# Layer 0 scores: four matmuls of 128 rows against six matmuls of 64 rows on two row halves

**Profile.** The page is one execution under the profiler, slowest core; times in us unless marked ns, Lnnn a source line. Parts: engine busy times, 40 slices in busy tenths (PEclk is TensorE's granted clock), DMA queues, the critical chain, the costliest instruction groups (busy, mean ns, idle before and its releaser), DMA issues.

```text
span 436.9 us, 7326 instructions; the slowest of 8 cores (426.2 to 436.9 us)
## 1 busy us (share of the span) xinstructions
PE 400.8 (92%) x2638; PEld 355.9 (81%) x2638; DVE 335.1 (77%) x527; ACT 272.2 (62%) x454; POOL 247.8 (57%) x145
## 2 busy tenths in 40 slices
PE   6597799999999989998999999999998997999985
PEld 5267677997898889787878988898888986888985
DVE  0299878986998898697869988989876158487882
ACT  1466777687677767865867777678755325434641
POOL 0175797777868678666867785778746201011421
PEclk9696999999999999999999999999999998999999
DMA  6839757855975795587558756765565100024443
GB/s 142 285 83 258 184 127 215 223 121 123 250 180 116 203 231 128 112 212 207 111 125 244 198 114 146 159 158 128 122 189 116 30 2 0 2 51 101 107 109 115
DMA packets 52531, 62.55 MB, mean 143 GB/s; under 512 B 5584, under 2 KB 45648, under 8 KB 52048
## 3 DMA queue, kind: packets, MB, share of 16 engines
q1 hardware_dynamic: 51952, 61.04, 56.0%
q10 hardware_dynamic: 544, 1.05, 1.1%
HBM read 19.60 MB, written 1.05 MB: 47 GB/s over the span
## 4 chain that ended last, share of the span: by engine, by line
PE 46%; DMA 15%; DVE 14%; POOL 9%; ACT 7%; SPq 6%; issue 3%; ACTq 0%; DVEq 0%
PE a_ps L337 25%; DMA pt<-turned 12%; PE m_ps L337 12%; PE s_ps L337 8%; POOL pt_lo L1044 8%; DVE turned L812 6%; SPq L285 6%; ACT pt_hi L632 4%; DMA x_raw<-x_dram 3%; DVE pexp L800 2%; DVE pt_lo L822 2%; DVE neg_max L988 1%; ACT kt L632 1%; ACT pexp L742 1%; PE s_ps L466 1%
## 5 line engine op out<-in xcount | busy, mean ns | idle before, releaser
L1044 POOL TENSOR_TENSOR pt_lo<-pt,pt_hi 128x1024 fp32r<-128x1024 f32 (+2 forms) x72 | 165.5, 2298 | 136.3 <-ACT pt_hi L632 135.9
L337 PE MATMUL a_ps<-v,pt_hi 128*128 128x256 f32 x1088 | 202.6, 287 | 19.8 <-POOL pt_lo L1044 18.8
L337 PEld LDWEIGHTS a_ps<-v,pt_hi 128*128 128x128 f32 x1088 | 172.1, 193 | 30.3 <-POOL pt_lo L1044 25.8
L812 DVE STREAM_TRANSPOSE turned<-pexp 128x1024 f32<-128x1024 f32 x72 | 149.4, 2075 | 9.0 <-DMA pt<-turned 5.2
L337 PE MATMUL a_ps<-v,pt_lo 128*128 128x256 f32 x544 | 154.7, 284 | 0.0
L337 PEld LDWEIGHTS a_ps<-v,pt_lo 128*128 128x128 f32 x544 | 104.9, 193 | 0.0
L632 ACT ACTIVATE pt_hi<-pt 128x1024 fp32r<-128x1024 f32 (+2 forms) x80 | 76.6, 967 | 42.4 <-DMA pt<-turned 42.4
L671 ACT ACTIVATE pexp<-pexp,neg_max 128x1024 f32<-128x1024 f32 x64 | 73.5, 1149 | 36.9 <-DVE neg_max L805 36.8
L800 DVE CUSTOM_DVE_ANT_0 pexp<-s_ps,fixed 128x1024 f32<-128x1024 f32 x64 | 78.1, 1220 | 23.3 <-PE s_ps L337 23.3
L337 PE MATMUL s_ps<-kt,qs 128*128 128x512 f32 x256 | 77.0, 424 | 2.5 <-ACT kt L632 2.5
L337 PEld LDWEIGHTS s_ps<-kt,qs 128*128 128x128 f32 x256 | 46.0, 193 | 15.6 <-issue 6.7
(11 more groups left out here) (119 smaller groups left out, 342.0 us busy)
## 6 DMA issues: line engine op xcount, KB each, us to landing
pt<-turned SPq DMA_DIRECT2D x288, 128.0 KB, 2.7
tok<-x_tok_dram SPq DMA_DIRECT2D x15, 512.0 KB, 6.3
x_raw<-x_dram SPq DMA_DIRECT2D x14, 512.0 KB, 5.2
kt<-kt SPq DMA_DIRECT2D x7, 512.0 KB, 5.9
x_raw<-x_dram ACTq DMA_DIRECT2D x2, 512.0 KB, 10.1
tok<-qkv_w_dram SPq DMA_DIRECT2D x1, 768.0 KB, 6.5
out_dram<-u SPq DMA_DIRECT2D x3, 256.0 KB, 3.0
fixed<-consts_dram SPq DMA_DIRECT2D x1, 576.0 KB, 15.5
```

The source lines that it names most:

```text
L337: return nc.tensor.matmul(o, a, b, start=start, stop=stop)
L812: nc.vector.transpose(turned_32[:, n % 2, :, :, :].rearrange("p q a c -> p a q c"), pexp[:, n % 2, :].rearrange("p (a r q) -> p a q r", a= ...
L1044: nc.gpsimd.tensor_tensor(by_quadrants(pt_lo, n, part), by_chunks(n, part), by_quadrants(pt_hi, n, part).bitcast(F32), ALU.subtract)\
```

**Starting point.**

| | before |
|---|---|
| time, median of 3 runs (lowest to highest) | 435.88 us (435.29 to 436.22) |
| the profiled execution: its own time, span of its slowest core | 438.65 us, 436.9 us |
| spans of the 8 cores | 426.2 to 436.9 us |
| PE busy | 400.8 us (92%) |
| DVE busy | 335.1 us (77%) |
| ACT busy | 272.2 us (62%) |
| POOL busy | 247.8 us (57%) |
| chain of waits, by engine | PE 46%, DMA 15%, DVE 14%, POOL 9%, ACT 7%, SP queue 6% |

**Computes.**

```python
# layer 0 (Wq, Wk: 64 x 256; Wv, Wu: 256 x 256)
v = einsum('oc,bcn->bno', Wv, x);  q = einsum('ic,bcn->bni', Wq, x);  k = einsum('ic,bcn->bin', Wk, x)
relation = softmax(einsum('bni,bim->bnm', q, k) / dist, axis=-1)
y = einsum('bnm,bmo->bno', relation, v)
u = einsum('oc,bchw->bohw', Wu, y)
x = relu(batch_norm(u over all 8 images) * gamma + beta + x)
# layer 1: group norm, q/k/v projections with biases, softmax(q k / 16), output projection
x = x + proj(attention(group_norm(x)))
```

**Change tried.** The projection weights are laid out twice, so that for key half 0 the projection puts k in partitions 0 to 63 and q in 64 to 127, and for key half 1 the other way round. `ks` holds each half of the keys once, high and low part, in the row half that is its own. `qs` holds both parts of q in both row halves: each half of the queries is split where the projection left it, and copied to the other row half, by ACT for image 0 and by one DMA for each half of each later image. The scores of a tile are six matmuls with 64 rows: high times high, high times low and low times high, each once on row half 0 (keys 0 to 511) and once on row half 1 (keys 512 to 1023), alternating. The product of the two low parts, which the four matmuls of before contained, is not made. In layer 1 the name `kt` is a view of `qs`. The declarations of semaphores are left out below.

```diff
--- before.py
+++ after.py
@@ -73,7 +73,7 @@
 QK = {(b, h): qk_step(b) + h for b in range(1, B) for h in range(2)}
 QK_TAKEN = {key: step + 1 for key, step in QK.items()}
 QK_LO_TAKEN = {key: step + 2 for key, step in QK.items()}
-K_DOUBLED = {b: qk_step(b) + 3 for b in range(1, B)}
+Q_COPIED = {key: step + 3 for key, step in QK.items()}
 
 X_LOAD = {(b, h): (2, 3)[h] if b == 2 else NT * (b - 2) + 1 + h for b in range(2, B) for h in range(2)}
 V_SHIFT = {(b, p): NT * (b - 1) + (4 if b == 1 else 3) + p
@@ -127,8 +127,8 @@
         in_lo = sb("in_lo", [P, KC, N], F32R)
 
 
-        qs = sb("qs", [P, 2, N], F32R)
-        kt = sb("kt", [P, 4, N], F32R)
+        qs = sb("qs", [P, 2, 2, N], F32R)
+        ks = sb("ks", [P, 2, 2, HALF], F32R)
 
         tok = sb("tok", [P, NT, C])
         v = sb("v", [P, 2, NT, 2 * C], F32R)
@@ -144,7 +144,7 @@
         u = sb("u", [P, KC, N])
         ut = sb("ut", [P, 2, C])
 
-        wqk_raw = sb("wqk_raw", [P, KC, P])
+        wqk_raw = sb("wqk_raw", [P, 2, KC, P])
         w0_whole = sb("w0_whole", [P, KC, C])
         w0_hi = sb("w0_hi", [P, KC, C], F32R)
         w0_lo = sb("w0_lo", [P, KC, C], F32R)
@@ -187,6 +187,8 @@
                         for i in range(2))
         qkv_raw, wp_t = tok[:, 0:3 * KC, :], tok[:, 3 * KC:4 * KC, :]
 
+        kt = qs[:, :, :, :].rearrange("p b s n -> p (b s) n")
+
         z_turned = v[:, (OWN + 1) % 2, :, :].rearrange("p t c -> p (t c)")\
             .rearrange("p (s k n) -> p s k n", s=2, k=KC)
         h_raw = tok[:, :, :].rearrange("p t c -> p (t c)").rearrange("p (k n) -> p k n", k=KC)
@@ -236,6 +238,12 @@
         def value_bank(layer, n):
             return a_ps[:, n % 2, :] if layer == 0 else (a_ps, m_ps)[n // 2 % 2][:, n % 2, :]
 
+        def own_rows(h):
+            return slice(h * INTER, (h + 1) * INTER)
+
+        def q_rows(h):
+            return own_rows(1 - h)
+
         def fold_bank(f):
 
             return a_ps[:, (1, 0, 1)[f], :].rearrange("p (k c) -> p k c", c=C)
@@ -256,7 +264,8 @@
         @block.sync
         def _(sp):
             first = (SIDE - ROWS_PER_TILE) * SIDE
-            sp.dma_start(wqk_raw[:, :, :], by_rows(wqk_t)).then_inc(wqk_loaded, 16)
+            sp.dma_start(wqk_raw[:, :, :, :].rearrange("p h k c -> p (h k c)"), wqk_t)\
+                .then_inc(wqk_loaded, 16)
             sp.dma_start(tok[:, 0, :], x_tok[0, :, 0:C]).then_inc(tok0_loaded, 16)
             sp.dma_start(inv_dist[:, first:], consts[:, 2 * P + first:]).then_inc(dist_loaded, 16)
             sp.dma_start(fixed[:, 0:2 * P + first], consts[:, 0:2 * P + first])\
@@ -266,12 +275,12 @@
             sp.dma_start(tok[:, NT // 2:, :].rearrange("p t c -> p (t c)"), x_tok[0, :, NT // 2 * C:])\
                 .then_inc(tok_loaded[1], 16)
 
-            def double_k(b):
-
-                sp.wait_ge(k_lo_done, 2 * b + 2)
-                slots = slice(2 * (b % 2), 2 * (b % 2) + 2)
-                sp.dma_start(kt[0:INTER, slots, :].bitcast(F32), kt[INTER:P, slots, :].bitcast(F32))\
-                    .then_inc(k_twice, 16)
+            def copy_q(b, h):
+
+                sp.wait_ge(q_lo_done, 2 * b + h + 1)
+                sp.dma_start(qs[own_rows(h), b % 2, :, half(h)].bitcast(F32),
+                             qs[q_rows(h), b % 2, :, half(h)].bitcast(F32))\
+                    .then_inc(q_copied[h], 16)
 
             def move_quadrants(layer, n):
 
@@ -349,25 +358,27 @@
                     pe.wait_ge(q_lo_done, 2 * b + h - 1)
                 pe.wait_ge(x_loaded[h], 16 * (b + 1))
                 for k in range(KC):
-                    last = mm(m_ps[:, h, :], wqk_raw[:, k, :], x_raw[:, k, half(h)],
+                    last = mm(m_ps[:, h, :], wqk_raw[:, h, k, :], x_raw[:, k, half(h)],
                               k == 0, k == KC - 1)
                 last.then_inc(qk_proj, 1)
 
             def scores_0(n):
                 b, t = divmod(n, NT)
                 if t == 0:
-                    pe.wait_ge(q_lo_done, 2 * b + 2)
-
+                    pe.wait_ge(k_lo_done, 2 * b + 2)
+                if t % (NT // 2) == 0:
+                    h = t // (NT // 2)
                     if b == 0:
-                        pe.wait_ge(k0_twice, 2)
+                        pe.wait_ge(q_lo_copied, h + 1)
                     else:
-                        pe.wait_ge(k_twice, 16 * b)
+                        pe.wait_ge(q_copied[h], 16 * b)
                 if n >= 2:
                     pe.wait_ge(scaled, n - 1)
-                for part in range(2):
+                for q_part, k_part in ((0, 0), (0, 1), (1, 0)):
                     for h in range(2):
-                        last = mm(s_ps[n % 2][:, h, :], qs[:, b % 2, rows(t)],
-                                  kt[:, 2 * (b % 2) + part, half(h)], part == 0, part == 1)
+                        last = mm(s_ps[n % 2][:, h, :], qs[own_rows(h), b % 2, q_part, rows(t)],
+                                  ks[own_rows(h), b % 2, k_part, :], q_part + k_part == 0,
+                                  q_part == 1)
                 last.then_inc(scores[0], 1)
 
             def attend(layer, n):
@@ -633,8 +644,8 @@
 
             def take_qk(b, h):
                 act.wait_ge(qk_proj, 2 * b + h + 1)
-                copy(kt[INTER:P, 2 * (b % 2), half(h)], m_ps[INTER:P, h, :]).then_inc(k_hi_done, 1)
-                copy(qs[0:INTER, b % 2, half(h)], m_ps[0:INTER, h, :]).then_inc(q_hi_done, 1)
+                copy(ks[own_rows(h), b % 2, 0, :], m_ps[own_rows(h), h, :]).then_inc(k_hi_done, 1)
+                copy(qs[q_rows(h), b % 2, 0, half(h)], m_ps[q_rows(h), h, :]).then_inc(q_hi_done, 1)
 
             def split_v(b, pair):
                 act.wait_ge(tok_shifted, NT // 2 * b + pair + 1)
@@ -672,16 +683,17 @@
                                      bias=neg_max[:, t:t + 1], accum_out=row_sum[:, t:t + 1])\
                     .then_inc(exps[0], 1)
 
-            def double_k0(part, h):
-
-                act.wait_ge((k_hi_done, k_lo_done)[part], h + 1)
-                return copy(kt[0:INTER, part, half(h)], kt[INTER:P, part, half(h)].bitcast(F32))
+            def copy_q0(part, h):
+
+                act.wait_ge((q_hi_done, q_lo_done)[part], h + 1)
+                return copy(qs[own_rows(h), 0, part, half(h)],
+                            qs[q_rows(h), 0, part, half(h)].bitcast(F32))
 
             for h in range(2):
                 take_qk(0, h)
-                double_k0(0, h)
+                copy_q0(0, h)
             for h in range(2):
-                double_k0(1, h).then_inc(k0_twice, 1)
+                copy_q0(1, h).then_inc(q_lo_copied, 1)
             for h in range(2):
                 split_v(0, h)
 
@@ -834,11 +846,11 @@
 
             def take_qk_lo(b, h):
                 dve.wait_ge(k_hi_done, 2 * b + h + 1)
-                less_hi(kt[INTER:P, 2 * (b % 2) + 1, half(h)], m_ps[INTER:P, h, :],
-                        kt[INTER:P, 2 * (b % 2), half(h)]).then_inc(k_lo_done, 1)
+                less_hi(ks[own_rows(h), b % 2, 1, :], m_ps[own_rows(h), h, :],
+                        ks[own_rows(h), b % 2, 0, :]).then_inc(k_lo_done, 1)
                 dve.wait_ge(q_hi_done, 2 * b + h + 1)
-                less_hi(qs[INTER:P, b % 2, half(h)], m_ps[0:INTER, h, :],
-                        qs[0:INTER, b % 2, half(h)]).then_inc(q_lo_done, 1)
+                less_hi(qs[q_rows(h), b % 2, 1, half(h)], m_ps[q_rows(h), h, :],
+                        qs[q_rows(h), b % 2, 0, half(h)]).then_inc(q_lo_done, 1)
 
             def add_gram(b):
                 dve.wait_ge(gram_done, NT * (b + 1))
@@ -1103,7 +1115,9 @@
                qkv_b[2 * C:3 * C], L1_conv_proj_b]
     shared = {
         "wqk_t_dram": np.ascontiguousarray(
-            np.concatenate([np.asarray(L0_conv_Wq), np.asarray(L0_conv_Wk)], axis=0).T),
+            np.stack([np.concatenate([np.asarray(a) for a in pair], axis=0).T.reshape(KC, P, P)
+                      for pair in ((L0_conv_Wk, L0_conv_Wq), (L0_conv_Wq, L0_conv_Wk))])
+            .transpose(2, 0, 1, 3).reshape(P, 2 * KC * P)),
         "wu0_t_dram": np.ascontiguousarray(np.asarray(L0_conv_Wu).T),
         "wv0_dram": np.ascontiguousarray(L0_conv_Wv),
         "qkv_w_dram": np.ascontiguousarray(L1_conv_qkv_w),
```

More of the change, by code:

```diff
@@ L199, in attention_blocks @@
         tok0_loaded = sem("tok0_loaded")
-        k_hi_done, k_lo_done, k0_twice, k_twice, q_hi_done, q_lo_done = (
-            sem(s) for s in ("k_hi_done", "k_lo_done", "k0_twice", "k_twice", "q_hi_done",
-                             "q_lo_done"))
+        k_hi_done, k_lo_done, q_hi_done, q_lo_done, q_lo_copied = (
+            sem(s) for s in ("k_hi_done", "k_lo_done", "q_hi_done", "q_lo_done", "q_lo_copied"))
+        q_copied = sems("q_copied")
         mean_set, shift_ps, shift_ready, tok_shifted, v_hi_done, v_lo_done = (
@@ L307, in _ @@
                     move_quadrants(0, g - 1)
-                for b in at_step(K_DOUBLED, g):
-                    double_k(b)
+                for b, h in at_step(Q_COPIED, g):
```

(1 more changed line is left out.)

**Predicted.** The prediction took TensorE to bound layer 0: shorter score steps save 15 us over 64 tiles, nearly half is given back, leaving 8 us, with copies and weight load at zero. It forecast 428 us, range 421 to 445 us.

**Outcome.** The kernel now needs 1.0% more time.

| | before | after |
|---|---|---|
| time, median (lowest to highest) | 436.05 us (435.29 to 449.07, 4 runs) | 440.66 us (440.15 to 442.07, 4 runs) |
| ratio to before | | 1.0105, 95% interval 1.0067 to 1.0142 |
| profiled execution: own time, span of its slowest core | 438.65, 436.9 us | 440.37, 438.6 us |
| spans of its 8 cores | 426.2 to 436.9 us | 434.9 to 438.6 us |
| PE busy | 400.8 us | 409.1 us |

The account below looks back on a forecast made before the run.

Parts of the forecast that it names:

- TensorE bounds layer 0: Layer 0: PE busy 87.66 of 90 us at full clock, so a shorter score step pays, but not in full.
- the two row halves run side by side: Score matmuls of a tile: the six, three on each row half, run in parallel and cost three, 0.70 us.
- The case of the row halves running one after the other: Score matmuls: six times 0.233 us is 1.40 us, 0.47 us more in each tile, about 465 us; chance 0.2.
- a tile costs three pitches, 0.70 us, 0.23 us less than before,: Score step: three matmuls of 0.233 us instead of four taking 0.93 us; 15 us less over 64 tiles.
- The emptying of the array: Shape changes on TensorE: 0.16 us each, two a tile, 21 us in all against 15 gained, 442 us; chance 0.15.
- Nearly half given back: Layer 0: with DVE 85% busy, a faster PE meets late low parts more often; 8 of 15 us remain.
- The copies of q and the doubled weight load at zero: Copies of q keep the volume of the copy of k; the doubled weight load at the start costs zero.

**Why the prediction was wrong.**

**The cause.** The kernel got 1% slower (440.66 against 436.05 us) since every tile now changes twice between matmuls of 128 and of 64 rows (of height, for short), and at each change the next matmul starts late and its weights are not loaded ahead. The two changes cost 0.38 us or so in a tile; the shorter stream saves 0.23 us. With only the score matmuls made into six of 64 rows, and all else as before, the median span of the cores with a granted clock of 0.96 or more was 435.05 us against 430.4 us: as large as the whole loss. With the whole change but score matmuls of 128 rows, four as before, that median (called the median core below) was 430.5 us against 431.25 us, and 431.1 against 430.4 us on a second chip: nothing of the loss is left beyond the noise of 1 to 3 us. The Trainium skill ("TensorEngine Tiling (Array Packing)", Key Properties) says that changing the tiling mode drains the engine; the trace agrees, with 0.21 us from the last 128-row matmul to the first pair where 0.12 us is usual, and 0.32 us from the last pair to the next 128-row matmul where 0.23 us is.

**That TensorE bounds layer 0** held. With one of four 128-row score matmuls left out, on the changed layouts, the median core took 420.3 us and not 430.5 us: 10.2 us of the 15 us that it occupies. A tiny 64-row matmul more in each tile of the kernel before took 18 us more of PE than the same with 128 rows, and the median core took 443.65 us and not 432.65 us. About two thirds of a change of PE work show here, where nearly half had been given back of the forecast gain.

**That the two row halves run side by side** held. The last two matmuls of a tile cover 0.39 us together, what one takes, and the pairs follow each other by 0.23 us. The case of the row halves running one after the other, for which 465 us had been given, did not come. The Trainium skill (same page and section) says that tiles of the array run matmuls in parallel; the trace agrees, with that 0.39 us.

**That a tile costs three pitches, 0.70 us, 0.23 us less than before,** is the step that failed, and with it the sign of the forecast (428 us, faster). It priced the pairs as if they stood in an unbroken stream. The score step measured 0.89 us by the chain of waits, and what comes behind it grew from 0.97 to 1.16 us (or from 2.86 to 3.07 us): 2.05 us where 1.90 us had been, 0.15 us more instead of 0.23 us less. With three score matmuls of 128 rows on the changed layouts the step was indeed 0.70 us and the kernel took 426.15 and 430.46 us, so the arithmetic was right for a kernel without changes of height.

**The emptying of the array** at each change of height stood in the prediction as the milder rival, at 0.16 us for each change and 442 us in all, with a chance of 0.15. It was the case that came, but its size was another. The traces show two parts for each change, about 0.09 us at the seam, and 0.10 to 0.11 us more at the next start. The 0.16 us had been the recorded duration less the pitch, so that the next matmul would start at the recorded end of the last. It starts 0.07 us before it, after value matmuls of 0.28 us, score matmuls of 0.39 us, projection matmuls of 0.59 us and an added tiny one of 0.27 us alike; ends are modelled in the record, so what these 0.07 us are stays open. The second part stood in no term: the first weight load of the new height begins with its own matmul, and the second load begins 0.11 us behind it. That this second part comes from the load is read from these times and was not tested apart. That 442 us lies near the measured 440.66 us is partly luck: 0.16 us was too little for a change, and 442 us counted the whole extra work while about half of it showed. The range allowed for this case; in the predicted time it was left at zero, though the rows gave it a price.

**Nearly half given back.** The prediction took 8 of 15 us to show. In the loss about half showed too: 0.15 us x 64 is about 10 us more PE work, and the device time rose by 4.6 us. From 30 to 335 us PE was busy 287.22 us before and 293.82 us after, so its idle time there fell by 6.6 us (stretch, its length, then busy us of PE, PEld, DVE, ACT and POOL, clock, DMA share, GB/s; before, then after):

```profile
30.00:335.00 305.00, 287.22 (x1989) 259.19 (x1987) 261.73 (x406) 219.56 (x366) 218.01 (x118) 0.99 0.68 169
```

```profile
30.00:335.00 305.00, 293.82 (x2102) 246.14 (x2102) 258.94 (x404) 219.04 (x362) 216.51 (x117) 0.99 0.65 167
```

The waits for POOL's low parts fell by as much, 18.8 to 12.3 us, in the kernel before and in the changed one (total us, times, longest):

```profile
PE a_ps L337 <- POOL pt_lo L1044: 18.8, 18, 3.7
```

```profile
PE a_ps L346 <- POOL pt_lo L1056: 12.3, 12, 2.5
```

**The copies of q and the doubled weight load at zero** held within what was resolved: with them and four 128-row score matmuls the median core was 0.75 us under the kernel before on one chip and 0.7 us over it on another.

**What to carry to other kernels.**

Price a change of matmul height (the number of partitions that the operands use) like an instruction: here about 0.19 us each way, in two parts, the late start of the first matmul and that of the second, behind weight loads that nothing hides. Splitting into row halves pays when the run of short matmuls between two changes is long enough: with 0.23 us saved for each four matmuls replaced and 0.38 us for a round trip, this step would have had to be about 1.7 times as long to break even (0.38 / 0.23, an estimate; no such step was run). One short 64-row matmul among 128-row ones pays the whole round trip: 8 columns of it added 0.39 us to a tile. Look at the step and at its successor together, since half of the cost stands in the rows of the latter (0.97 to 1.16 us), while the busy time of the changed matmuls fell from 77.0 to 63.0 us.

**What the runs showed of the hardware.**

Two fp32r matmuls of 64 rows and 512 columns on different row halves, writing different PSUM banks, overlap: a pair took the 0.39 us of one and pairs followed each other at 0.23 us. Within a stream of one height a weight load of 0.19 us hides under the matmul before it and matmuls of 256 columns follow at 0.12 us; across a change between 64 and 128 rows the first load begins with its own matmul, and that matmul 0.07 us before the recorded end of the one before it, whichever the length of that one (0.27 to 0.59 us). And a matmul of 8 columns with 64 rows cost 0.28 us more in a stream of 128-row matmuls than the same with 128 rows (a score step of 1.32 us against 1.04 us): using half of the array in one instruction was dearer than using all of it.
